# Fusing a state-space mixer stage and a cross-attention stage into one block, with the last chunk of the one laced into the head of the other

**Trace summary.** The page is one execution under the profiler, slowest core; times in us unless marked ns, Lnnn a source line. Parts: engine busy times, 40 slices in busy tenths (PEclk is TensorE's granted clock), DMA queues, the critical chain, the costliest instruction groups (busy, mean ns, idle before and its releaser), DMA issues. The chain is left out here.

```text
span 1633.4 us, 26576 instructions
## 1 busy us (share of the span) xinstructions
PE 1390.1 (85%) x9904; PEld 868.9 (53%) x9904; DVE 807.7 (49%) x2200; ACT 443.5 (27%) x939; POOL 232.1 (14%) x208
## 2 busy tenths in 40 slices
PE   6899999998689999999999985866666666668996
PEld 3777777775467777777777753211111111116663
DVE  0656667767556767676767663100000000003997
ACT  2434443342134343434343431000000000001333
POOL 1111111110022222222222211000000000001221
PEclk9899999999899999999999996899889888988999
DMA  9342212322123111152111106999999999981563
GB/s 357 118 126 91 90 60 85 91 79 77 65 110 126 44 58 39 67 214 81 41 58 39 51 30 247 372 423 427 423 425 427 424 425 427 424 352 52 183 216 129
DMA packets 76034, 309.17 MB, mean 189 GB/s; under 512 B 9803, under 2 KB 14923, under 8 KB 58552
## 3 DMA queue, kind: packets, MB, share of 16 engines
q1 hardware_dynamic: 74680, 307.91, 48.9%
q0 software_dynamic: 1024, 0.27, 0.1%
q10 hardware_dynamic: 256, 0.00, 0.0%
HBM read 274.33 MB, written 33.82 MB: 189 GB/s over the span
## 5 line engine op out<-in xcount | busy, mean ns | idle before, releaser
L1406 PE MATMUL exp_bank<-all_ring,exp_hm 128*32 128x512 f32 x976 | 150.0, 728 | 102.9 <-DMA all_ring<-in_e_W 54.5
L1442 DVE TENSOR_TENSOR exp_gu<-exp_up,exp_gate 128x512 f32<-128x512 f32 x16 | 11.1, 692 | 400.2 <-ACT exp_gate L1451 400.2
L152 PE MATMUL mix_bank<-all_ring,mxw_win 128*128 128x256 f32 x672 | 156.6, 386 | 2.1 <-POOL all_ring L850 2.1
L152 PEld LDWEIGHTS mix_bank<-all_ring,mxw_win 128*128 128x128 f32 x672 | 126.5, 192 | 28.5 <-issue 9.0
L1406 PEld LDWEIGHTS exp_bank<-all_ring,exp_hm 128*32 128x32 f32 x976 | 30.6, 121 | 207.7 <-DMA all_ring<-in_e_Wg 77.6
L1159 POOL TENSOR_TENSOR crs_pr<-crs_pr,crs_rden 128x1232 f32<-128x1232 f32 x32 | 71.9, 2248 | 408.8 <-DVE crs_rden L1126 408.8
L1428 PE MATMUL exp_bank<-all_ring,exp_guT 128*32 128x512 f32 x512 | 112.1, 650 | 15.5 <-DVE exp_guT L1445 12.5
L964 PE MATMUL crs_bank<-crs_x1T,att_q_w 128*128 128x128 f32 x1024 | 121.4, 278 | 0.7 <-ACT crs_x1T L1038 0.7
L964 PEld LDWEIGHTS crs_bank<-crs_x1T,att_q_w 128*128 128x128 f32 x1024 | 118.6, 194 | 1.6 <-ACT crs_x1T L1038 1.1
L999 PE MATMUL crs_bank<-att_o_w,crs_yT 128*128 128x512 f32 x256 | 118.3, 605 | 0.0
L728 PE MATMUL mix_bank<-mxw_wout,all_ring 128*128 128x512 f32 x256 | 112.7, 593 | 1.6 <-DVE all_ring L778 1.6
(11 more groups left out here) (270 smaller groups left out, 2262.5 us busy)
## 6 DMA issues: line engine op xcount, KB each, us to landing
all_ring<-in_e_W SPq DMA_DIRECT2D x62, 2048.0 KB, 26.1
all_ring<-in_e_Wg SPq DMA_DIRECT2D x31, 2048.0 KB, 27.3
all_ring<-in_xT SPq DMA_DIRECT2D x8, 1024.0 KB, 7.8
all_ring<-scratch_rates SPq DMA_DIRECT2D x64, 128.0 KB, 4.1
all_z<-in_x SPq DMA_DIRECT2D x16, 512.0 KB, 4.0
crs_x<-scratch_x SPq DMA_DIRECT2D x32, 256.0 KB, 2.8
scratch_x<-crs_x SPq DMA_DIRECT2D x32, 256.0 KB, 2.0
scratch_x2T<-crs_x2T SPq DMA_DIRECT2D x32, 256.0 KB, 2.0
```

Source lines behind the costliest of these rows:

```text
L152: last = nc.tensor.matmul(bank[:, i * BT:(i + 1) * BT], hold["win"][:, k, m * P:(m + 1) * P], hold["xT"][b % 2][:, k, :], start=(k == 0), ...
L1406: last = nc.tensor.matmul(bank[w][q * ROWS:(q + 1) * ROWS, :], hm[u][:, k, :], weights[:, at:at + FQ], start=(k == 0), stop=False)
```

**Starting point.**

| | before |
|---|---|
| median of 3 runs | 1642.09 us (1636.29 to 1642.18) |
| the profiled execution | 1635.03 us |
| its span in the trace | 1633.4 us, mean granted TensorE clock 0.943 |
| TensorE matmul (PE) busy | 1390.1 us, 85% |
| TensorE weight load (PEld) busy | 868.9 us, 53% |
| VectorE (DVE) busy | 807.7 us, 49% |
| ScalarE (ACT) busy | 443.5 us, 27% |
| GpSimd (POOL) busy | 232.1 us, 14% |

**Task.**

```python
# mixer (Mamba-2 SSD over chunks; 16 heads, batch 0's states scaled for both batches), residual, LayerNorm
proj = xs @ W_in.T;  conv_out = causal 4-tap convolution(proj[..., :1536])
C_, B_, xin = split(conv_out);  A = A_param * softplus(dt + dt_bias)
out = (ssd(xin, A, B_, C_)[0] / norm) @ W_out.T;  x1 = layernorm(x + out)
# cross attention to the context, causal mask, residual, LayerNorm
att = softmax(causal(q @ k.T / sqrt(32)));  x2 = layernorm(x1 + (att @ v) @ o_w + o_b)
# slot attention over x2 (16 slots x 16 heads), 16 gated experts on the slots, attention back to tokens, LayerNorm
```

**Patch.** Both stages become one `Block`, `mixer_cross_stage`, with one set of PSUM banks; the functions of the mixer are handed over in a dict `first`. The cross stage's tiles lie in the space of the mixer's input weights `win`, whose last use is the last projection, and its first two loads are issued during chunk 14. The last chunk (`END`) does not turn B and does not advance the state, and its TensorE calls alternate with the turns, queries and scores of tiles 0 and 1. The LayerNorms and stores of the last two chunks move into the first cross steps. The clearing of `z` moves from VectorE to GpSimd, and two steps more are written out ahead of the first loop. The first expert weights and two slot weights are fetched from step 5 on. In every cross step the calls on TensorE, ScalarE and VectorE stand in another order. The diff, cut to its core (the mixer's functions are otherwise only indented anew):

```diff
+    PROJ, BTURN, XTURN, SCORE = bank[0:2], bank[2], bank[3], [SC[:, i, :] for i in range(4)]
+    STATE, Y, OUT, LAST_OUT = BTURN, XTURN, SCORE[0:2], (bank[0][:], bank[3][:])
...
+    def outputs(c):
+        return OUT if c < LAST else LAST_OUT
...
+        wait_later(pe, s["state_added"], c)
+        if c < LAST:
...
-FIRST_UNITS = {1: (0, 1), CHUNKS - 2: (2, 3), CHUNKS: (4, 5)}
+MIXER_OVER = 5
+LATE_ROWS = {0: CHUNKS - 2, 2: CHUNKS - 1}
+LATE_STORES = {1: CHUNKS - 2, 3: CHUNKS - 1}
+FIRST_UNITS = {MIXER_OVER: (0, 1), CHUNKS - 2: (2, 3), CHUNKS: (4, 5)}
...
+def mixer_cross_stage(nc, io, hold, ring, ring_in):
+    with Stage(nc, "mix", hold["arena"], PROJ1_AT) as mt:
+        hold["banks"] = mt.banks(4)
+        hold["score_banks"] = mt.stack.enter_context(nc.psum_tensor("mix_scores", [P, HG, 512], F32))
+        first = mixer_parts(nc, io, hold, mt)
+        with Stage(nc, "crs", hold["win"][:].rearrange("p k n -> p (k n)"), KC * CONV) as st:
+            cross_rows(nc, io, hold, ring, ring_in, st, first)
...
+    SC, (TO, AV, TOK, SLOT) = hold["score_banks"], hold["banks"]
...
-                def step(t, u, half, seq):
-                    turn_probs(pe, t)
-                    if before(t, 1):
-                        turn_x2(pe, t - 1, 1 - u)
-                    if ahead(t, 2):
-                        turn_x1(pe, t + 2, u, half + 1)
-                    weigh_values(pe, t, seq(0))
-                    if before(t, 1):
-                        slot_scores(pe, t - 1, 1 - u)
-                    if ahead(t, 1):
-                        score(pe, t + 1, seq(1))
-                    project_out(pe, t)
-                    if before(t, 1):
-                        turn_slots(pe, t - 1)
-                    if ahead(t, 2):
-                        queries(pe, t + 2)
-                    if before(t, 1):
-                        weigh_tokens(pe, t - 1, 1 - u)
...
-                def step(t, u, half, seq):
-                    take_probsT(act, t)
-                    if before(t, 1):
-                        take_x2T(act, t - 1, 1 - u, half - 1 + u)
-                    if ahead(t, 2):
-                        take_x1T(act, t + 2)
-                    take_yT(act, t)
-                    if before(t, 1):
-                        slot_exponents(act, t - 1)
-                    if ahead(t, 1):
-                        exponents(act, t + 1)
-                    if before(t, 1):
-                        take_slotsT(act, t - 1)
-                    scale_rows(act, t, u, half)
...
-                def step(t, u, half, seq):
-                    if before(t, 2):
-                        add_tokens(dve, t - 2, seq(-2))
-                    if ahead(t, 1):
-                        take_queries(dve, t + 1)
-                    if before(t, 1):
-                        slot_maxima(dve, t - 1, seq(-1))
-                    if ahead(t, 1):
-                        take_scores(dve, t + 1, isinstance(t, int) and (t + 1) % CHUNKS == 0)
-                    if before(t, 1):
-                        slot_sums(dve, t - 1, seq(-1))
-                    residual(dve, t, u)
-                    if ahead(t, 1):
-                        denominators(dve, t + 1)
-                    norm(dve, t)
...
+                if c == END - 1:
+                    sp.wait_ge(mix["proj_done"], MAIN + 1)
+                    for u in range(2):
+                        sp.wait_ge(first["x1_stored"][u], 16)
+                    load(sp, 0, 0)
+                    load(sp, 1, 1)
+                    sp.dma_start(ob[:], broadcast(io["o_b"].rearrange("(o n) -> o n", o=1), [P, D])).then_inc(s["ob_in"], 16)
...
+                if isinstance(t, int) and t in LATE_STORES:
+                    first["store"](sp, LATE_STORES[t])
...
+            first["turn"](pe, END)
+            pe.wait_ge(hold["cross_in"], 3 * 16)
+            turn_x1(pe, 0, 0, 0)
+            first["score"](pe, END)
+            queries(pe, 0)
+            turn_x1(pe, 1, 1, 0)
+            first["weigh_steps"](pe, END)
+            score(pe, 0, 0)
+            queries(pe, 1)
+            first["project_out"](pe, END)
+            def step(t, u, half, seq):
+                turn_probs(pe, t)
+                if ahead(t, 2):
+                    turn_x1(pe, t + 2, u, half + 1)
+                weigh_values(pe, t, seq(0))
+                if before(t, 1):
+                    turn_x2(pe, t - 1, 1 - u)
+                if ahead(t, 1):
+                    score(pe, t + 1, seq(1))
+                if before(t, 1):
+                    slot_scores(pe, t - 1, 1 - u)
+                project_out(pe, t)
+                if before(t, 1):
+                    turn_slots(pe, t - 1)
+                if ahead(t, 2):
+                    queries(pe, t + 2)
+                if before(t, 1):
+                    weigh_tokens(pe, t - 1, 1 - u)
...
+            take_x1T(act, 0)
+            take_x1T(act, 1)
+            exponents(act, 0)
+            def step(t, u, half, seq):
+                take_probsT(act, t)
+                if ahead(t, 2):
+                    take_x1T(act, t + 2)
+                take_yT(act, t)
+                if before(t, 1):
+                    take_x2T(act, t - 1, 1 - u, half - 1 + u)
+                if ahead(t, 1):
+                    exponents(act, t + 1)
+                if before(t, 1):
+                    slot_exponents(act, t - 1)
+                    take_slotsT(act, t - 1)
+                scale_rows(act, t, u, half)
+                if isinstance(t, int) and t in LATE_ROWS:
+                    first["normalise"](act, LATE_ROWS[t])
...
+            first["weigh_x"](dve, END)
+            first["mask_scores"](dve, END)
+            dve.wait_ge(hold["cross_in"], 3 * 16)
+            take_queries(dve, 0)
+            first["rate_outputs"](dve, END)
+            take_scores(dve, 0, True)
+            denominators(dve, 0)
+            take_queries(dve, 1)
+            first["residual"](dve, END)
+            first["norm"](dve, END - 1)
+            def step(t, u, half, seq):
+                if before(t, 2):
+                    add_tokens(dve, t - 2, seq(-2))
+                if ahead(t, 1) and before(t, 1):
+                    take_queries(dve, t + 1)
+                if ahead(t, 1):
+                    take_scores(dve, t + 1, isinstance(t, int) and (t + 1) % CHUNKS == 0)
+                if before(t, 1):
+                    slot_maxima(dve, t - 1, seq(-1))
+                if ahead(t, 1):
+                    denominators(dve, t + 1)
+                if before(t, 1):
+                    slot_sums(dve, t - 1, seq(-1))
+                residual(dve, t, u)
+                norm(dve, t)
+                if isinstance(t, int) and t == 1:
+                    first["norm"](dve, END)
...
```

More of the change, by code:

```diff
@@ L625, in layernorm @@
     return last
[L628 to L682, removed]
@@ L685, in turn @@
             last.then_inc(s["b_turned"], 1)
[L686 to L749, removed]
@@ L752, in weigh_x @@
[L752 to L763, removed]
@@ L765, in advance_state, with score @@
-        def advance_state(dve, c):
-            dve.wait_ge(s["y_done"], c + 1)
-            dve.wait_ge(s["state_done"], c + 1)
+        pe.wait_ge(s["convX"], NX * (b + 1))
+        wait_later(pe, s["yT_done"], 2 * c)
+        for g in range(GROUPS):
+            last = nc.tensor.transpose(XTURN[:, g * P:(g + 1) * P], conv[:, 8 + g, at:at + P], hold["ident"][:])
+        last.then_inc(s["x_turned"], 1)
+    def score(pe, c):
+        at, conv = (c % 2) * P, hold["conv"][c // 2 % 2]
+        wait_later(pe, s["res_done"], 2 * c)
+        for g in range(GROUPS):
@@ L768, in advance_state @@
             for h in range(HG):
                 r = slice(h * HD, (h + 1) * HD)
[L770 to L776, removed]
-            for b in range(BATCH):
-                nc.vector.tensor_tensor(yT[:, b, :], Y[:], rateT[c % 2][:, b * GROUPS:(b + 1) * GROUPS, :].rearrange("p g t -> p (g t)"), ALU.mult).then_inc(s["yT_done"], 1)
@@ L780, in residual @@
-        def residual(dve, c):
-            u = c % 2
-            dve.wait_ge(x_arrived[u], 16 * (c // 2 + 1))
-            wait_later(dve, s["x1_done"], c - 1)
-            for b in range(BATCH):
-                dve.wait_ge(s["out_done"], 2 * c + b + 1)
-                nc.vector.tensor_tensor(xr[u][:, b, :], OUT[b][:], x_in[u][:, b, :], ALU.add).then_inc(s["res_done"], 1)
-        def norm(dve, c):
-            u = c % 2
-            dve.wait_ge(s["res_done"], 2 * c + 2)
-            wait_later(dve, s["x1_done"], c - 1)
-            norm_factors(nc, dve, s["ln_step"], LN_STEPS * c, [xr[u][:, b, :] for b in range(BATCH)], stats[u])
-            nc.vector.scalar_tensor_tensor(stats[u][:, :, 11:12], stats[u][:, :, 6:7], -1.0, stats[u][:, :, 9:10], ALU.mult, ALU.mult).then_inc(s["stats_done"], 1)
@@ new lines, in score, with add_to_state @@
+                last = nc.tensor.matmul(SCORE[h][:, g * P:(g + 1) * P], conv[r, 4 + g, at:at + P], conv[r, g, at:at + P], start=True, stop=True)
```

(85 more changed lines are left out.)

790 lines of the change are left out of this document (407 added, 383 removed).

**Estimate beforehand.** TensorE was taken to set the pace except at the seam; 21 us there (22.9 less about 2) plus 5 us in the steps made 26 off 1642: 1616, rounded to 1615 us, range 1604 to 1626.

**After the run.** Faster: a run takes 1.0% less time than it did.

The kernel took 1622.38 us (median of 4 runs, 1620.04 to 1624.86) against 1641.04 us for the kernel before on the same chip (4 runs): a ratio of 0.9897, 95% interval 0.9882 to 0.9912, or about 18.7 us less. The profiled execution has a span of 1618.4 us, 15.0 us shorter than before. In what follows a turn is a transposition on TensorE, and the seam is the stretch from the first turn of the last mixer chunk to the first turn of probabilities in the cross stage.

What follows compares the result with a forecast made beforehand.

Steps and rivals of the forecast that it cites:

- The seam: From the last chunk's first turn to the first turn of probabilities: savings of 22.9 us, 21 after about 2 come back.
- The two big waits: TensorE's idle 13.42 us for store, barrier and load of x1, and 6.08 us for tile 0's softmax, would go.
- the slow first queries: First queries of the cross stage, 5.46 us behind the idle stretch, would cost 3.84 us, 1.62 us less.
- the two dropped operations: In the last mixer chunk, dropping the turn of B saves 0.60 us and the state product 1.16 us.
- The order of the calls in a step: In the cross steps: 5 us gained, two thirds of about 8 us TensorE idle, as VectorE reaches the softmax earlier.
- What comes back: About 2 us lost to two chunks' LayerNorms and the last residual between VectorE's softmax steps of tiles 0 to 2.
- The strongest way to the other side: Slot scores wait 1 us for turned x2 in some 30 steps: 30 us lost, about 1651 us; chance of slower 0.03.
- That the gain would reach the end: Experts start when the cross stage ends, so the whole 26 us should shorten the kernel's total time.

**Why the prediction was right, with sizes that were not.**

The main cause of the measured outcome: the seam between the mixer and the cross stage became shorter, so that the first step of the cross stage starts 28.2 us earlier, and the 30 steps behind it gave 12.0 us of that back, chiefly in waits for loads of `x1` that had been queued behind 6 and 4 MB of weights. That these waits cost the time is shown by a run: with the weights fetched right behind a load of `x1`, and no longer right ahead of the next one, the kernel took 1609.1 us, 13.3 us less than the change. The forecast of 1615 us (1604 to 1626) held the 1622.4 us measured, but it was reached with three terms that were each too small and in part cancelled. That the time fell inside the range is in part luck: the gain was 18.7 us, and 26 were forecast.

- **The seam, forecast 22.9 us, less 2: right in kind, too small.** From the first turn of the last chunk to the first turn of probabilities TensorE took 46.3 us before and 20.0 us after. The two big waits, for the store, barrier and load of `x1` (13.42 us) and for the softmax of tile 0 (6.08 us), the slow first queries (1.62) and the two dropped operations (1.76) went as forecast. Left out of the sum were waits of 0.63 and 0.81 us inside the last chunk, 0.69 and 0.45 us in the first cross operations, and 0.48 us by which the first turn ran slower; with them the list gives 25.9 of the 26.3 us. Another 1.9 us came from chunk 14. There TensorE waited 3.39 us for VectorE's tap convolution; now VectorE does its last taps ahead of a LayerNorm, and TensorE waits 2.09 us for the residual behind that LayerNorm.

- **The order of the calls in a step, forecast 5 us: near in the end, by two errors.** The bound was taken from TensorE's idle time, 3.12 us in 200. That was too small a bound: the undisturbed step fell from about 16.3 to 15.8 us, and with all disturbances repaired the old orders took 1609.7 us and the new ones 1598.4, so the order is worth 11.3 us. Waits for VectorE's addition of tokens are some two fifths of it (4.5 us); the rest was hidden in what the profile counts as busy. As the change was made, the order shows as only 3.7 us (1626.1 us with the old orders), and in the kernel of two stages as 5.4 (1634.7 us with the new orders). With the new orders the steps behind the fetches in steps 5 and 16 are longer than the undisturbed ones by 11.0 and 5.6 us, and with the old ones by some 7.3 and 0.6. That a shorter step leaves a load less time is the reading of this, and it was not tried by itself.

- **What comes back, forecast 2 us: the step that failed.** The prediction gave 2 us for the LayerNorms of the last two chunks and the last residual, which now stand among the first cross steps, and did not price the fetches of weights at all. Of these the change had gathered 6 MB in step 5; the fetches of 4 MB in steps 14 and 16 were there before. Against undisturbed steps of 15.8 us, what was priced cost 3.0 us (step 2) and 6.5 us (step 3), and what was not priced 11.0 (step 7), 2.7 (step 16, a part of which is the causal mask) and 5.6 us (step 18), 28.8 us together. Moving the fetches behind a load took 13.3 us off the time. Moving the last chunk's LayerNorm into a gap of VectorE cut its step from 22.3 to 16.1 us, though the median fell by only 1.8 us, to 1620.5. Moving ScalarE's scaling of the late mixer rows brought nothing alone (1624.4 us). All three together took 1598.4 us.

- **The strongest way to the other side, 1 us a step in which the slot scores wait for the turned x2, 30 us in all: did not happen.** TensorE's waits between 433 and 940 us have no row for it. What did lose time was elsewhere, above all in the DMA queue.

- **That the gain would reach the end: right.** From the first operation of the experts stage to the end the kernel took 638.4 us before and 638.1 us after. The stretch ahead of it, from step 30 on, grew by 1.4 us; there VectorE waits 2.45 us where it waited 1.42 at the end of the stage, which now closes two nested stages. That this is the cause is read from the code and was not tried.

Open: from the turn of probabilities of step 31 to the end the profiled runs that keep the new orders and the fused block took between 672.9 (the change as made, in the fastest of its four runs) and 678.5 us. So a gain in the steps of one profiled run can be some us larger than that of its median, and the gains of single repairs do not add up: 13.3, 1.8 and -2.0 us alone, 24.0 together. A part of this is the clock of TensorE in step 2, told below; the rest is not shown.

**What to carry to other kernels.**

When a stall goes away, price what the freed time now runs into: look for each load that is issued behind a bulk transfer on the same queue, and put the bulk right behind a small load that the pipeline needs, so that it has a whole step before the next one. If two engines serve two chains in turn, see that both lists take the chains in the same order; with VectorE's list alone exchanged, the version that took 1609.1 us took 1744.7. A stretch that is shown 98% busy can still hold gains of 3%: the step fell from about 16.3 to 15.8 us, more than the 1.6% that TensorE was shown idle.

**What the runs showed of the hardware.**

- A wait of TensorE cost more than its length. Behind the wait of 6.42 us for a load the granted clock was 0.63 in the next 14 us. In finer windows it was 0.50, the lower of the two levels of 1.2 and 2.4 GHz, from the end of the wait at 542.7 to 552 us, and 1.00 from 554 us on. The slot scores there took 3.78 us, not 2.05, and the step was 11.0 us longer. The Trainium skill says in "TensorE: Matmul & The Clock Gate", section "HAM oscillation — how this bites in real kernels", that waits for DMA let the clock fall back and that the work behind them runs slow; the trace agrees.
- Behind shorter waits the clock did not follow from what the rows show. With ScalarE's late rows moved alone it was 0.65 from 448 to 457 us, and with all three repairs 1.00 in the same stretch; TensorE was busy 8.10 of 9 us in both, and the wait ahead of it was 0.79 us in both.
- A load of 256 KB issued behind 6 MB had its tile there about 16 us later, where the median from 428 to 600 us is 2.7 us. The Trainium skill says in "DMA: Bandwidth & Descriptors", section "Queues, rings and completion order", that each DMA engine takes descriptors in the order of the ring; the trace agrees, since the tile was there only when the 6 MB had gone through (the engines were busy all the time up to 540 us), and such a load issued 14 us behind the same 6 MB kept nobody waiting.
